# Decoder kernel: item 0's v projection placed ahead of its q projection, with v's weights loaded third

**Trace summary.** How to read it: one execution, slowest core, us unless ns; L and a number is a source line. 1 busy time by engine, 2 the same in 40 slices (tenths; PEclk the granted TensorE clock), 3 DMA queues, 4 the chain that set the end, 5 groups by cost and what they waited for, 6 DMA issues and landing times.

```text
span 433.5 us, 9123 instructions; the slowest of 8 cores (431.1 to 433.5 us)
## 1 busy us (share of the span) xinstructions
PE 421.2 (97%) x3190; PEld 395.2 (91%) x3190; DVE 331.2 (76%) x777; ACT 303.0 (70%) x776; POOL 124.2 (29%) x163
## 2 busy tenths in 40 slices
PE   8999999999999999999999999999999999999993
PEld 8999999999998999999999999898889889999893
DVE  2798876787978788887999799988998665444027
ACT  3679687579675688898878886988899754332240
POOL 0235222003010435044070075314472422405000
PEclk9999999999999999999999999999999999999998
DMA  7935321440411076517760648045561541000002
GB/s 212 312 110 170 123 98 50 110 159 2 147 54 45 21 174 198 121 48 151 189 163 0 147 114 239 2 130 163 133 196 43 191 146 50 0 2 2 0 12 87
DMA packets 18029, 46.75 MB, mean 108 GB/s; under 512 B 2752, under 2 KB 3520, under 8 KB 17984
## 3 DMA queue, kind: packets, MB, share of 16 engines
q1 hardware_dynamic: 17984, 46.17, 37.4%
HBM read 32.53 MB, written 1.05 MB: 77 GB/s over the span
## 4 chain that ended last, share of the span: by engine, by line
PE 78%; DVE 12%; DMA 4%; SPq 2%; issue 2%; ACT 1%; DVEq 0%; ACTq 0%
PE job L286 46%; PE out L834 8%; PE probsT L817 7%; PE scores L286 5%; PE probsT L286 4%; DMA rows_sb<-in_acts 3%; PE scores L785 3%; PE scores L807 2%; DVE scores L1212 2%; PE job L660 2%; DVE pT_lo L1225 2%; SPq L645 2%; DMA pack<-nat 1%; DVE x L1326 1%; DVE stats L1266 1%
## 5 line engine op out<-in xcount | busy, mean ns | idle before, releaser
L286 PE MATMUL job<-region,ring 128*128 128x256 f32 x960 | 125.8, 285 | 1.3 <-DVE region L1038 0.7
L286 PEld LDWEIGHTS job<-region,ring 128*128 128x128 f32 x960 | 118.7, 191 | 3.0 <-DVE nat L1157 0.7
L1048 POOL TENSOR_TENSOR ring<-stage,ring 128x1024 fp32r<-128x1024 f32 x25 | 60.3, 2421 | 69.8 <-ACT ring L906 69.7
L1225 DVE TENSOR_TENSOR pT_lo<-probsT,pT_hi 128x512 fp32r<-128x512 f32 x96 | 64.7, 682 | 8.0 <-ACT pT_hi L978 7.2
L978 ACT ACTIVATE pT_hi<-probsT 128x512 fp32r<-128x512 f32 x96 | 56.8, 601 | 15.6 <-PE probsT L817 8.1
L970 ACT ACTIVATE probs<-scores,neg_max 128x256 f32<-128x256 f32 x128 | 59.5, 476 | 6.3 <-DVE neg_max L1212 4.3
L817 PE MATMUL probsT<-ident,probs 128*128 128x128 f32 x384 | 56.3, 273 | 0.0
L1084 POOL COPY inv_rep<-inv_sum 128x512 f32<-128x512 f32 x16 | 12.8, 800 | 137.8 <-DVE inv_sum L1221 137.8
L1212 DVE CUSTOM_DVE_ANT_0 scores<-scores,mask_add 128x256 f32<-128x256 f32 x128 | 51.4, 441 | 0.1
L286 PE MATMUL job<-ring,region 128*128 128x256 f32 x384 | 51.2, 285 | 0.0
L286 PEld LDWEIGHTS job<-ring,region 128*128 128x128 f32 x384 | 47.7, 191 | 0.6 <-DVE nat L1157 0.2
(11 more groups left out here) (146 smaller groups left out, 738.4 us busy)
## 6 DMA issues: line engine op xcount, KB each, us to landing
stage<-in_w SPq DMA_DIRECT2D x47, 512.0 KB, 3.9
pack<-nat SPq DMA_DIRECT2D x96, 128.0 KB, 2.4
rows_sb<-in_rows SPq DMA_DIRECT2D x3, 768.0 KB, 7.4
stage<-in_acts SPq DMA_DIRECT2D x4, 512.0 KB, 4.9
rows_sb<-in_acts SPq DMA_DIRECT2D x2, 512.0 KB, 11.4
x<-in_x SPq DMA_DIRECT2D x2, 512.0 KB, 11.8
out<-x SPq DMA_DIRECT2D x4, 256.0 KB, 2.0
rows_sb<-in_w SPq DMA_DIRECT2D x1, 512.0 KB, 10.5
```

The source lines that it names most:

```text
L286: mm = pe.matmul(out, lhs[a], rhs[b], start=first and n == 0, stop=last and n == 2)
L1048: ins = eng.tensor_tensor(lo[:, rest], raw[:, rest], hi[:, rest], ALU.subtract)
L1225: dve.tensor_tensor(pT[1][:, g % 2, :, :], two(probsT_ps[g % 2]), pT[0][:, g % 2, :, :], ALU.subtract).then_inc(s_pT_lo, 1)
```

**Starting point.**

| what | value |
|---|---|
| time, median of 3 runs | 435.07 us (434.77 to 435.88) |
| profiled execution: time, span of the slowest core | 435.27 us, 433.5 us |
| spans of the eight cores | 431.1 to 433.5 us |
| busy: PE, DVE, ACT, POOL | 421.2, 331.2, 303.0, 124.2 us |
| chain that ended last, by engine | PE 78%, DVE 12%, DMA 4% |
| conversion of a whole weight piece on ACT (128x1024), mean | 1036 ns |
| granted TensorE clock, 0 to 60 us | 1.00 |

**Task.**

```python
# layer 0: cross attention, 16 heads of 64
normed = x * rsqrt(mean(x*x) + 1e-6) * norm_w
q, k, v = heads(normed @ wq), heads(ctx @ wk), heads(ctx @ wv)
x = x + heads_back(softmax(q @ k.T) @ v) @ wo
# layer 1: self attention, cross attention (16 heads of 32, biases, masks), feed forward
x = layernorm(x + mha(x, x, mask_qk))
x = layernorm(x + mha(x, ctx, mask_k))
x = layernorm(x + relu(x @ w1 + b1) @ w2 + b2)
```

**Modification.** Two constants change. In the list of first loads the small table `cols` goes out behind the third piece instead of ahead of it. In the first line of `PLAN` the third piece is `v0` instead of `q0`, and v's job for item 0 stands ahead of q's; `xT0` and `q0` become pieces four and five and stand behind `k0b`; `sumsq0` stands behind `q0b` instead of ahead of it. With `NSPLIT` 4 it is now `v0` that is converted in two halves, and `q0` in one. No operation is added or removed.

```diff
-FIRST_LOADS = "p0 p1 cols p2 p3 p4 x0 p5 p6 p7 x1"
+FIRST_LOADS = "p0 p1 p2 cols p3 p4 x0 p5 p6 p7 x1"

 PLAN = """
-*cT0 *k0 f0 f1 *q0 *xT0 k0a k0b *v0 rms0 rms1 f2 q0a sumsq0 q0b v0a *xT1 v0b f3
+*cT0 *k0 f0 f1 *v0 k0a k0b *xT0 *q0 v0a v0b rms0 rms1 f2 q0a q0b sumsq0 *xT1 f3
 s0 *cT1 *k1
 s1 sumsq1 q1a e0 q1b k1a e1 t0 k1b
```

**Predicted.** Loads bound the start, then a chain of waits almost all on TensorE; queue waits would start k1a at about 30.3 us instead of 25.0, 5.3 us later and hardly absorbed, giving 440.4 us (438.4 to 442.4).

**Outcome.** Run time went up by 1.7%.

| | before | after |
|---|---|---|
| time, median | 434.99 us (434.77 to 435.88, 4 runs) | 442.59 us (441.18 to 444.88, 4 runs) |
| ratio, 95% interval | | 1.0174 (1.0146 to 1.0201) |
| profiled execution: time, span of the slowest core | 435.27, 433.5 us | 441.18, 439.4 us |
| spans of the eight cores in it | 431.1 to 433.5 us | 436.6 to 439.4 us |
| TensorE's third group of scores (line 785) starts, by core | 32.9 to 34.1 us | 38.2 to 40.0 us |

The changed kernel is 1.7% slower. The profiled execution is the fastest of its four. The last row places the loss: the third group of scores starts 5.9 us later on the slowest core (34.10 and 40.01), and that core's span is 5.9 us longer. What lies behind that group takes 398 to 400 us on every core of both.

The account below looks back on a forecast made before the run.

Parts of the forecast that it names:

- the path: In ACT's and DVE's in-order queues: waiting behind jobs delays cT1's low half from 24.4 to 30.2 us, and so k1a.
- the sum: At k1a: start at about 30.3 us against 25.0, 5.3 us later, with nearly nothing to absorb it: 440.4 us.
- The direction: Whole kernel: slower, chance 0.91, against 0.06 the same and 0.03 faster.
- The chain of delays: Up to cT1: q0's matmuls near 17.7 us instead of 14.1, sumsq0 at 22.2, POOL's end 28.1, cT1's low half 30.2.
- The step from the sums of squares: DVE to POOL: sumsq0 reached at 22.2 us, 1.4 us until POOL starts, its chain ending about 28.1 against 22.38.
- Nothing later absorbs it: Behind k1a's start: TensorE, 97% busy, has nearly nothing to absorb the 5.3 us.
- The step that failed: TensorE at q1: xT1 ready near 25.3 us, q1 runs until 28.4, TensorE then waits, k1a starts at about 30.3.

**Why the prediction was right in the path and wrong in the sum.**

The prediction was 440.4 us (438.4 to 442.4); the kernel takes 442.59. The direction and the way were right; the sum lacked a term: it let TensorE keep its full speed after the new waits.

**The main cause.** The change put conversions and the sums of squares behind jobs in engines that take their work in order. That delays the low half of cT1 (the second batch's context), for which TensorE waits ahead of the second item's k, and with it everything behind: 5.9 us. With fill matmuls in all the gaps, so that TensorE's clock never fell, the changed order took 441.00 us beside 435.14 for the kernel before. With v still ahead of q but xT0, q0, xT1 and the sums of squares put back ahead of the jobs, and one more group of fill matmuls, it took 436.83 us. So v ahead of q, arranged like that, costs 0.6% (0.3 to 0.9%), and the places in the queues the rest.

The starts of TensorE's groups of scores say where the loss sits. The first group starts 1.5 us later than before (means of eight cores), and the second follows after 11.3 us instead of 7.4 where the clock costs nothing. With the sums of squares alone put back, these 11.3 us are 9.1; with all four entries put back, 7.4. So some 2.2 us go to the place of the sums of squares and some 1.7 us to that of the others, most likely to xT1's, for whose low half TensorE then waits (1.75 us); xT1 was not moved alone. With xT0 and q0 alone converted ahead of k0's job the kernel took 441.54 us, no less: q0's matmuls then waited until DVE had emptied k0's bank.

**The chain of delays: right up to q1's start.** The forecast had q0's matmuls at 17.7 us, the sums of squares at 22.2, POOL's roots done at 28.1, q1 (q's job of the second item) at 25.3 and cT1's low half ready at 30.2. The slowest core has 17.79, 22.18, 27.99 (the first maxima behind the roots), 25.22 and 30.03. The step from the sums of squares was also seen alone: in the kernel before, with only them moved behind q's job, k1a, the first half of the second item's k, waits up to 1.81 us for cT1's low half, and seven of eight cores lose about 2 us.

**Nothing later absorbs it: right.** In the profiled executions of the kernel before and of the changed one, 398 to 400 us lie between the third group of scores and the end, on every core.

**The sum: 5.3 us forecast, 7.6 measured.** The step that failed is the one behind q1's start. The forecast took q1 at its length before, 3.0 us, so that it would end at 28.4, TensorE would only wait for cT1, and all behind would keep its length. It priced the waits at their own length and put at nothing what idle time does to TensorE's clock. Around idle times of 1.07, 0.80 and 1.92 us the granted clock fell from 1.00 to 0.50, and the 36 matmuls of q1 and k1a took 7.25 us on the slowest core where they had taken 4.54; q1 ended at 30.6 or so. The Trainium skill, in "TensorE: Matmul & The Clock Gate", section "What's actually happening", gives two states of this clock, at 1.2 and 2.4 GHz. The trace agrees: 0.50 and 1.00, and in stretches of 0.4 us a value between them only where one passes into the other (1.00, 0.93, 0.50 on the slowest core).

In the profiled execution, at 441.18 us, this costs little. Six cores hide the fall in the wait for cT1; on the two where the clock had fallen before q1 began, it adds 0.35 and 0.6 us. The other three executions, of 442.07 to 444.88 us, have cores of 440 to 443 us and were not profiled. What a fall can cost was seen in two kernels close to this one: with fill matmuls in three of the gaps, and with xT0 and q0 converted ahead of k0's job. On six of their sixteen profiled cores q1 ran at the full clock and the fall came in k1a, where no wait hides it: the second group of scores starts 1.5 us later, and a neg_max (DVE's small product of the maxima and the roots) then meets a subtraction of GpSimd, for 1.65 us more. These six have spans of 440.9 to 443.0 us, the other ten of 436.6 to 439.2. That the slow cores of the changed kernel's other executions had the same is likely from their height, and not shown.

With the falls removed by fill matmuls in every gap the time was 441.00 us, a ratio of 1.0137 (1.0118 to 1.0155), whose interval holds the 1.0124 of the forecast. The fill matmuls themselves cost nothing there: the second group of scores starts 11.3 us behind the first on all eight cores, as on the six above. The price of the falls and of what they bring, about 1.7 us, is the difference of two losses (7.6 and 5.9 us) whose intervals just overlap.

**The waits are not worth their length one by one.** With the sums of squares alone put back ahead of q0's second half, k1a followed q1 without a gap, and on the two cores whose clock still stood the second group of scores came 9.1 us behind the first instead of 11.3. Yet the time was 442.18 us: a neg_max of DVE met GpSimd's 2.40 us subtraction and took 2.34 us instead of 0.16, and the clock fell on every core, on some ahead of this and on some behind it. The Trainium skill, in "SBUF — State Buffer", section "Who interferes with whom", says that a DVE instruction with two SBUF inputs contends with a GpSimd instruction that reads SBUF, that the port pair they share is an exclusive lock, and that the order of issue decides which of them blocks. The trace agrees: this neg_max reads raw_max and rstd, started 0.08 us behind the subtraction and ended with it. The profiled execution of the changed kernel has no more of this than the kernel before: on every core of both one neg_max takes 1.29 us (on the slowest it ends with such a subtraction) and one, near 150 us, 1.80.

**Not settled.** In the profiled execution the cores that lose are those whose clock fell before q1 began. Why it falls at different moments on different cores, and so which core sets the time, was not tested.

**What to carry to other kernels.**

Moving an entry of one shared schedule moves it on every in-order engine: follow each engine's own list and ask what now stands in front of a dependent chain, here sums of squares, 14 small root operations and the maxima that hold the next conversion. When a change opens idle time on TensorE, price not the gap alone but the matmuls behind it at half the clock, on the worst core. A wait that is repaired alone may hand its gain to the next collision; look at the trace of the repair before concluding from its time.

**What the runs showed of the hardware.**

- The clock fell on all eight cores of the changed kernel around gaps none of which exceeds 1.92 us (0.50 from 25 to 31 us on the slowest). With fill matmuls in three of the gaps it fell on four cores behind a gap of 1.8 us (0.55 from 31 to 34 us) and stayed at 1.00 on the other four, which had the same gap.
- Useless matmuls on the identity in every gap up to k1a kept it at 1.00 on all eight cores (441.00 us); put into some gaps only, they moved the fall to a place where no wait hides it (444.53 us against 442.59, with intervals that just overlap).
- A DVE instruction of 0.16 us on 128x2 elements took up to 2.34 us where GpSimd's 2.40 us subtraction had started 0.08 us ahead of it.
